# Two attention layers on four images: work moved into the two pauses at the start of the first image and of the last image's second layer

### Which function is being tuned?

```python
# layer 0, per image (x: 4 images of 256 x 4096)
q = Wq @ x + bq; k = Wk @ x + bk; v = Wv @ x + bv        # 32, 32 and 256 rows
attn = softmax(q.T @ k, axis=1)                           # 4096 x 4096, over the first index
x = gamma * (v @ attn) + x
# layer 1, per image
theta = theta_w @ x + theta_b                             # 32 rows
phi = maxpool2(phi_w @ x + phi_b); g = maxpool2(g_w @ x + g_b)   # 32 and 128 rows, 1024 positions
attention = softmax(theta.T @ phi, axis=-1)               # 4096 x 1024
x = gamma * (out_w @ (g @ attention.T) + out_b) + x
```

### What does the change do?

In the plan of the first image, the V0 and V0L jobs of chunks 6 and 7 go from their places among the maxima to behind job M. In the plan of the last image, layer 1, the four maxima jobs of chunk 1's second half of keys and job M of chunk 1 go from tiles 0 to 5 of chunk 0 into `before[GATE]`, on the banks X0, O0, X1 and X2. The first-half maxima of chunk 7, made during chunks 4 and 5, go from tiles 5 and 6 on bank X2 to tiles 1 and 2 on bank X1. No job is added or dropped.

```diff
-    begin = [*rounding(0, 0, 0), *rounding(0, 0, 1)]
+    begin, deferred = [*rounding(0, 0, 0), *rounding(0, 0, 1)], []
     for c in range(NCH):
         k, kl, v0, vl0, v1, vl1 = project0(0, c, [turn[(3 * c + i) % len(turn)] for i in range(3)])
         st = [maxima(0, 0, 0, c - 1, s, st_turn[(4 * c + s) % 3]) for s in range(SUBS)] if c else []
-        begin += st[:2] + [k, v0, kl] + st[2:] + [vl0, v1, vl1]
+        if c < NCH - 2:
+            begin += st[:2] + [k, v0, kl] + st[2:] + [vl0, v1, vl1]
+        else:
+            begin += st[:2] + [k, kl] + st[2:]
+            deferred += [v0, v1, vl0, vl1]
         if c + 2 < NCH:
             begin += rounding(0, 0, c + 2)
     begin += [maxima(0, 0, 0, NCH - 1, s, (X0, O0, A, X1)[s]) for s in range(SUBS)]
     begin.append(Job("M", 0, 0, 0, 0))
+    begin += deferred
...
-    before[GATE] = [d2, *add, *rnd, k1, k1k, g1, k1m, t1, *st, Job("M", 1, b, 0, 0), Job("XC", 1, b, c, 0), k1q, k1l, t1l]
+    st_next = [maxima(1, b, 1, 1, s, (X0, O0, X1, X2)[s]) for s in range(SUBS)]
+    before[GATE] = [d2, *add, *rnd, k1, k1k, g1, k1m, t1, *st, Job("M", 1, b, 0, 0), Job("XC", 1, b, c, 0), k1q, k1l,
+                    t1l, *st_next, Job("M", 1, b, 1, 0)]
...
                 if n in (4, 5) and not more:
                     for i in range(2):
-                        put(g + 5 + i, 1, maxima(1, b, NCH - 1, 0, 2 * (n - 4) + i, X2))
+                        put(g + 1 + i, 1, maxima(1, b, NCH - 1, 0, 2 * (n - 4) + i, X1))
...
-            else:
-                for s in range(SUBS):
-                    put(g + s, 3, maxima(1, b, 1, 1, s, X0))
-                put(g + 5, 1, Job("M", 1, b, 1, 0))
```

### What did one profiled run look like?

How to read it: one execution, slowest core, us unless ns; L and a number is a source line. 1 busy time by engine, 2 the same in 40 slices (tenths; PEclk the granted TensorE clock), 3 DMA queues, 4 the chain that set the end, 5 groups by cost and what they waited for, 6 DMA issues and landing times.

```text
span 2650.2 us, 38444 instructions
## 1 busy us (share of the span) xinstructions
PE 2579.8 (97%) x11696; PEld 2077.9 (78%) x11696; DVE 2033.6 (77%) x3384; ACT 1745.2 (66%) x3182; POOL 1942.3 (73%) x1528
## 2 busy tenths in 40 slices
PE   7999999999999999999999999999999999999978
PEld 6788888787778888877777888887777788888756
DVE  6678888777878887876887777787688778877766
ACT  6566666675776666666587666666658666666566
POOL 5677777665897777766698777776669877777667
PEclk9999999999999999999999999999999999999989
DMA  2000000110120000011022000001002100000012
GB/s 92 1 17 17 17 17 17 32 57 25 57 82 23 17 17 25 25 33 49 17 72 80 17 25 17 17 17 49 25 17 89 64 17 17 17 17 17 17 48 73
DMA packets 47658, 88.99 MB, mean 34 GB/s; under 512 B 5344, under 2 KB 5472, under 8 KB 47456
## 3 DMA queue, kind: packets, MB, share of 16 engines
q1 hardware_dynamic: 46896, 85.73, 10.0%
q10 hardware_dynamic: 560, 0.79, 0.1%
HBM read 52.70 MB, written 33.55 MB: 33 GB/s over the span
## 4 chain that ended last, share of the span: by engine, by line
PE 89%; DVE 4%; issue 2%; POOL 1%; ACT 1%; DMA 1%; SPq 1%; POOLq 0%; ACTq 0%; DVEq 0%
PE o_ps L1094 19%; PE o_ps L1091 19%; PE o_ps L1095 19%; PE aux L1128 11%; PE s_ps L1059 10%; PE aux L1105 3%; PE aux L1145 2%; PE aux L1162 2%; PE aux L1109 2%; DVE mx L908 2%; PE aux L1141 1%; PE aux L1137 1%; DVE acc L870 1%; POOL prob_l L655 1%; PE aux L1165 1%
## 5 line engine op out<-in xcount | busy, mean ns | idle before, releaser
L655 POOL TENSOR_TENSOR prob_l<-prob,prob_h 128x512 fp32r<-128x512 f32 x1280 | 1645.5, 1295 | 654.6 <-PE o_ps L1095 544.7
L714 ACT ACTIVATE prob<-s_ps 128x512 f32<-128x512 f32 x1280 | 767.2, 599 | 754.2 <-PE s_ps L1059 748.7
L908 DVE TENSOR_REDUCE mx<-aux 128x1 f32<-128x512 f32 x1257 | 859.8, 685 | 345.5 <-PE aux L1128 340.3
L1091 PE MATMUL o_ps<-prob_h,vh 128*128 128x512 f32 x2304 | 909.2, 395 | 3.7 <-ACT prob_h L717 1.3
L1094 PE MATMUL o_ps<-prob_l,vh 128*128 128x512 f32 x2304 | 903.8, 392 | 2.1 <-POOL prob_l L655 1.4
L1095 PE MATMUL o_ps<-prob_h,vl 128*128 128x512 f32 x2304 | 900.3, 391 | 0.0
L870 DVE TENSOR_TENSOR acc<-prob,acc 128x512 f32<-128x512 f32 x1187 | 814.0, 686 | 56.1 <-ACT prob L714 36.8
L717 ACT ACTIVATE prob_h<-s_ps 128x512 fp32r<-128x512 f32 x1280 | 764.9, 598 | 0.0
L1059 PE MATMUL s_ps<-queries,keys 128*128 128x512 f32 x1280 | 523.4, 410 | 25.0 <-DMA queries<-nm_turned 23.8
L1128 PE MATMUL aux<-keys,queries 128*128 128x512 f32 x1257 | 508.6, 405 | 13.0 <-DVE mx L908 8.0
L1091 PEld LDWEIGHTS o_ps<-prob_h,vh 128*128 128x128 f32 x2304 | 434.3, 188 | 104.0 <-ACT osb L728 10.6
(11 more groups left out here) (125 smaller groups left out, 1642.1 us busy)
## 6 DMA issues: line engine op xcount, KB each, us to landing
xa<-x SPq DMA_DIRECT2D x32, 512.0 KB, 3.7
xp<-x SPq DMA_DIRECT2D x32, 512.0 KB, 3.7
spill<-xa SPq DMA_DIRECT2D x32, 512.0 KB, 2.8
xa<-spill SPq DMA_DIRECT2D x32, 512.0 KB, 3.7
y<-xa SPq DMA_DIRECT2D x32, 512.0 KB, 2.8
queries<-nm_turned SPq DMA_DIRECT2D x256, 1.0 KB
xp<-spill SPq DMA_DIRECT2D x3, 512.0 KB, 4.8
prob<-w_in ACTq DMA_DIRECT2D x1, 640.0 KB, 5.6
```

Of the source, the lines that this page charges most:

```text
L655: nc.gpsimd.tensor_tensor(out=prob_l[:, i, :], in0=prob[:, i, :], in1=prob_h[:, h % RING, :].bitcast(f32), op=ALU.subtract).then_inc(pl_re ...
L714: nc.scalar.activation(prob[:, h % PRING, :], s_ps[s][:, :], ACT.Exp).then_inc(p_ready, 1)
L908: ins = nc.vector.tensor_reduce(out=dst, in_=bank[:, :], axis=AX.X, op=ALU.max)
L1091: mm(out[:, :], value(vh, l, t, ct), prob_h[:, i, :], start=t == 0, stop=False)
```

### How fast was the old version?

| what | value |
| --- | --- |
| time, median of 3 (range) | 2654.15 us (2653.09 to 2655.64) |
| profiled execution: time, span | 2652.04 us, 2650.2 us |
| TensorE busy (share of span) | 2579.8 us (97%) |
| VectorE, ScalarE, GpSimd busy | 77%, 66%, 73% |
| TensorE share of the chain that ended last | 89% |
| one V0 job on TensorE at the full clock, from its first product to the next job's | 1.42 us |
| one `prob_l` difference on GpSimd | 1.295 us |
| granted TensorE clock, mean of the execution | 0.993 |

### What did the forecast say?

The prediction took TensorE, 97% busy, to bound the kernel. Gains of 3.5 us (first image), 6.3 us (last image, chunk 1) and 2.8 us (chunks 4 and 5) sum to 12.6 us: 2641.5 us, range 2637.0 to 2646.5.

### Faster or slower?

Change in run time: -0.26%.

The changed kernel took 2648.15 us (median of 12 executions, 2642.69 to 2649.37), the kernel before 2654.42 us (median of 12) beside it. The ratio is 0.9974, 95% interval 0.9967 to 0.9982: 6.3 us faster by the medians, 4.8 to 8.8 us by the interval, where 12.6 us were forecast. The executions of the changed kernel are spread over 6.7 us and go with TensorE's mean clock: those at 0.994 or 0.995 took 2642.69 to 2645.57 us, those at 0.991 to 0.993 took 2647.20 to 2649.37 us. The profiled execution, 2642.69 us, was the fastest of the twelve, so two traces of the changed kernel are shown: this short one, and one of 2648.48 us, an ordinary length.

The account below looks back on a forecast made before the run.

Parts of the forecast that it names:

- What bounds the kernel, and where the time can come from: Whole kernel: TensorE bounds it at 97% busy, so time can only come from its few holes and slow stretches.
- The first image's pause: First image: four V0 jobs fill TensorE's 6.80 us wait before its first score, ending the slow clock behind it; 3.5 us.
- the first exponential stays near 64.4 us: First image: the first exponential hardly moves, since ScalarE must first copy the last values off the score bank.
- The prediction's way to a slower kernel: First pause: clock falls anyway, V0 jobs take up to 10 us, scores 4 us late, X1 collides; 2660 us, slower 0.01.
- The last image's pause: Last image, chunk 1: rows written in the pause end the 4.05 us wait and low clock behind it; 6.3 us.
- Chunks 4 and 5 on bank X1: Last image: the 2.3 us excess per chunk is mostly waiting for bank X2; X1 regains 1.4 us each, 2.8 us.
- The sum: Whole kernel: the three gains add to 12.6 us, 0.47%, giving 2641.5 us; chance of over 0.2% faster 0.93.

### Why was the prediction wrong?

The changed kernel is 6.3 us faster because of its two moves in the last image: the second maxima in the pause gave 5.6 us and the maxima of chunks 4 and 5 gave 2.0 us, each measured as a difference of kernels. The main cause of the shortfall from 12.6 us is the first image: the four V0 jobs that went into its pause were to give 3.5 us and gave nothing that can be measured. With those jobs gone from their old places, TensorE's clock already falls ahead of the pause (mean of 0.50 to 0.80 from 50 to 57 us, where it was 1.00). Two executions of the changed kernel were traced and are called the short one (2642.69 us, the fastest of twelve) and the ordinary one (2648.48 us).

**What bounds the kernel, and where the time can come from: right.** TensorE is busy 97% of the span, and all that the change moved lies in the few holes and slow stretches around two pauses and in two chunks.

**The first image's pause, forecast 3.5 us: wrong.** The step was that four V0 jobs in the pause keep TensorE busy, so that the clock, 0.50 for ten microseconds behind the pause before (from 58.9 to 76.0 us, as finer windows show), stays high in the first tiles, and that taking them from their old places costs nothing. With this move alone the kernel took 2652.18 us against 2652.3 us, a ratio of 1.0003 (0.9994 to 1.0011). With the two other moves and not this one it took 2644.62 us, 7.7 us faster than the kernel before beside it, while the full change came out 6.3 us faster. Three things stood against the forecast, and each is seen in the traces.

First, the jobs were taken from a stretch that needed them. Before, TensorE was busy for 6.7 of the 7 us from 43 to 50 us; now for 4.2, with a hole of 2.5 us there and one of 2.8 us behind it, while the chain of key projection, ScalarE copies and VectorE maxima runs on. The clock fell there, in all three traces taken with the V0 jobs moved: its mean from 50 to 57 us was 0.50 to 0.80, against 1.00 in all five with them in place. Then the V0 jobs themselves ran partly at half speed and took 7.4 us (short execution) and 7.7 us (ordinary one) instead of 5.7.

Second, the V0 jobs stand ahead of the first score on TensorE. Before, the score came as soon as the rows of maxima had landed, at 63.5 us, 3.8 us behind the issue of their write (59.71 us). With the change the writes were issued at 58.89 us in the short execution and at 60.61 us in the ordinary one, so by the same 3.8 us, as an estimate, the rows had landed at 62.7 and 64.4 us; but the score had to wait for the last V0 product and came at 64.2 and 66.2 us. The second score waited another 0.63 us until ScalarE had copied the last values off its bank. That the first exponential stays near 64.4 us was wrong too: it came at 65.12 us in the short execution and at 67.11 us in the ordinary one.

Third, a full pause does not by itself carry the clock through the first tiles. With 48 products whose result nobody reads in the pause and the V0 jobs in their old places, the clock was 1.00 up to 65.6 us and still fell in tile 0, behind holes of 1.05 us, while TensorE waited for the maxima's rows, and 0.86 us, while it waited for the first exponentials. With 19 more products in the holes of tiles 0 and 1 it stayed at 1.00 in the traced execution, and the maxima product behind tile 2 came 3.5 us earlier (76.60 to 73.06 us). So the price of 3.5 us was right, and its condition was not enough. Nor are the holes alone what decides. With the V0 jobs moved, three traces have the same holes in tile 0 (0.63 or 0.64, 0.34 or 0.35, and 1.04 to 1.06 us) with the clock at 1.00 ahead of them: in two it fell in tile 0, in the third, the short execution, it stayed at 1.00. What decides between them is not shown. The prediction's way to a slower kernel named part of this, the clock falling inside the pause and the V0 jobs and the scores late, with 10 and 4 us where the ordinary execution had 7.7 and 2.7.

The outcome differs between executions: against the kernel before, the maxima product behind tile 2 came 2.6 us earlier in the short one and 3.2 us later in the ordinary one. Of the 2.6 us, 1.0 us was there before the changed stretch began, and that is luck: near the start, where the programs are the same, the products reach their full-clock durations at 12.3 us in the short execution, at 14.7 us in the ordinary one and at 14.6 us in the kernel before. The Trainium skill, page "TensorE: Matmul & The Clock Gate", section "A second HAM failure mode: psum-queue depth-cycling", says that short idle spells between groups of products can make the clock swing between its two levels. The trace with the filled pause agrees (1.00, then 0.50 behind holes of at most 1.05 us); the short execution of the changed kernel, at 1.00 behind holes of 0.63, 0.35 and 1.04 us, shows that it need not happen. The same page of the Trainium skill, section "What's actually happening", says that the point at which the clock rises differs between runs of one kernel. Our two traces of the same program agree (12.3 and 14.7 us). Its first fall differs as well: in one it came inside the hole of 2.47 us, in the other 1.9 us behind the end of the hole of 2.49 us.

**The last image's pause, forecast 6.3 us: right in mechanism, slightly too large.** The step was that the second maxima and job M of chunk 1, moved into the pause, end the wait for chunk 1's rows and the low clock behind it. Alone, this move took the kernel from 2652.3 to 2646.66 us, 5.6 us (ratio 0.9975, 0.9966 to 0.9985). The wait of 4.05 us for the rows of maxima is gone and so is the low clock behind it. What I had not counted is that the low clock of the start now lasts 10.3 us from the first score (2531.30 to 2541.6 us) where it lasted 7.1 us before (2533.35 to 2540.4 us). Why the clock returned later wasn't tried; the move takes TensorE work out of those tiles, and the moved maxima products themselves ran at half speed, 3.5 us behind the one before.

**Chunks 4 and 5 on bank X1, forecast 2.8 us: too large.** The step was that the two maxima of chunk 7 in each of these chunks wait mostly for bank X2, and regain 1.4 us each on X1. Moving them to bank X1 and to tiles 1 and 2 was worth 2.0 us, the difference of two kernels in one call (2646.66 and 2644.62 us), and 1.0 us in each chunk by GpSimd's restarts (14.05 to 13.06 us). In one such chunk TensorE waited 0.73 and 0.55 us for VectorE's reductions before and 0.57 us once after, so a wait of this kind did go. That the bank and not the place in the chunk gives this was not shown, as both changed together. I had counted 0.5 us for the two added products; 1.3 us of excess over a plain chunk remain, and GpSimd waits 0.84 and 0.47 us for TensorE there.

**The sum.** 0 (between 1.6 us gained and 2.9 us lost, by the interval of 1.0003) + 5.6 + 2.0 gives 7.6 us; 6.3 us were measured as medians, within the intervals. Whether moving the V0 jobs costs 1 us or nothing stays open: the full change at 0.9974 (0.9967 to 0.9982) and the change without them at 0.9970 (0.9959 to 0.9982) can't be told apart. Moving them with the stretch ahead and the holes of the tiles kept full was not tried.

### What carries over to other kernels?

When work is moved into a pause, look at what its old place becomes: it may have been the only thing that kept TensorE, and its clock, going while a chain on the other engines ran. A pause filled for the clock's sake may be filled in vain if the start of the pipeline behind it has holes: here the clock then fell in three of four traces. So look at the holes between the first products as well as at the pause. And take more than one trace where executions of one program spread over several microseconds: the one profiled here was the fastest of twelve and showed a gain of 9.3 us by its span, where the median had 6.3.

### What did the runs show of the hardware?

A hole need not be long for the clock to fall. With TensorE fully busy at 1.00 from 57 to 62.4 us, holes of 1.05 and 0.86 us were followed by the half clock from 65.6 to 75.9 us. Once down, it stayed down for 10.2 us, although TensorE was busy for 3.25 of 4 and then 4.00 of 4 us. With 19 products of 128x256 in the holes behind the first one, the clock stayed at 1.00 in the traced execution. But the same holes don't always have this effect: behind 0.63, 0.35 and 1.04 us the clock stayed at 1.00 in one execution of the changed kernel and fell behind 0.64, 0.34 and 1.06 us in another.

Two executions of one program can differ by where the clock rises: the first rise came at 12.3 us in one and at 14.7 us in the other, which is 1.0 us of time at 44 us. And unused products in an idle stretch cost nothing that could be measured where the engine only waits: 48 of them, 5.9 us, left the time as it was (2644.60 and 2644.62 us) and the first score where it was (63.45 and 63.55 us).
